# Context sums, centring and bias adds move between engines at the head of a gated block kernel

## The edit

The context arrives token-first, as full rows, and TensorE sums it with products of one column (a context tile as the stationary operand, a column of ones moving) into PSUM bank 7; ScalarE copies the 16 columns out. The channel-first context of the core's own batch is a separate small input that is read later. ScalarE, not GpSimd, adds the negative mean to x. GpSimd adds the bias rows of blocks 0, 1, 2, 3, 5 and 7, VectorE those of 4 and 6; for that ScalarE copies the rows of blocks 0 and 2 to SBUF too. The second chunk of x is issued ahead of the query weight (`w0`), TensorE takes four transposes before the mean of the weight, and VectorE the statistics of the second chunk before the centring of the weight. VectorE's and ScalarE's order over the blocks changes a little.

```diff
-        ctxT = ubuf[:, 0:KD * N].rearrange("p (k n) -> p k n", k=KD)
+        ctx_all = ubuf[:, 0:NT * D].rearrange("p (t d) -> p t d", d=D)
+        rbE = gbuf[:, 2560:3072].rearrange("p (b e) -> p b e", b=2)
...
+        POOL_BIAS = (0, 1, 2, 3, 5, 7)
+        DVE_BIAS = (4, 6)
+        BIAS_COPIES = ("even", 0, 1, 2, 3)
+
+        def bias_added(engine, b):
+
+            if b in POOL_BIAS:
+                engine.wait_ge(a_odd, POOL_BIAS.index(b) + 1)
+            else:
+                engine.wait_ge(a_even, DVE_BIAS.index(b) + 1)
...
             def ctx_load(i):
-                c = slice(N // 2 * i, N // 2 * (i + 1))
-                sp.dma_start(ctxT[:, :, c], ctx_in[:, :, c]).then_inc(ld_ctx[i], 16)
+                c = slice(NT // 2 * i, NT // 2 * (i + 1))
+                sp.dma_start(ctx_all[:, c], a["ctx"][:, c]).then_inc(ld_ctx[i], 16)
             x_load(0)
+            x_load(1)
             sp.dma_start(w0, a["L0_xattn_WT"]).then_inc(ld_w0, 16)
-            x_load(1)
             ctx_load(0)
...
-            sp.dma_start(keysT, a["ctxT"].rearrange("(k p) n -> p k n", p=P)[:, :, 0:S]).then_inc(ld_kv, 16)
-            sp.dma_start(kvals, a["ctx"]).then_inc(ld_kv, 16)
+            sp.dma_start(keysT, a["ctxT"]).then_inc(ld_kv, 16)
+            sp.dma_start(kvals, a["ctx"][:, 0:TB]).then_inc(ld_kv, 16)
...
-                pool.wait_ge(a_turned, 2 * h + 2)
-                for t in range(4 * h, 4 * h + 4):
-                    nc.gpsimd.tensor_scalar(x[:, t, :], x[:, t, :], negm[:, t:t + 1], 1.0, ALU.add, ALU.mult).then_inc(a_xm, 1)
...
-            def add_bias(i):
-
-                b = 2 * i + 1
-                pool.wait_ge(a_rbB, i + 1)
+            def add_bias(b):
+
+                row = rbB[:, b // 2, :] if b % 2 else rbE[:, b // 2, :]
+                pool.wait_ge(a_rbB, BIAS_COPIES.index((b // 2) if b % 2 else "even") + 1)
                 pool.wait_ge(a_c0, b + 1)
                 nc.gpsimd.tensor_tensor(xc[:, tiles(b), :], xc[:, tiles(b), :],
-                                        rbB[:, i, :].unsqueeze(1).to_broadcast([P, TB, D]), ALU.add).then_inc(a_odd, 1)
+                                        row.unsqueeze(1).to_broadcast([P, TB, D]), ALU.add).then_inc(a_odd, 1)
...
-            add_bias(0)
-            add_bias(1)
-            add_bias(2)
-            add_bias(3)
+            for b in POOL_BIAS:
+                add_bias(b)
...
             a_stats(0)
+            a_stats(1)
...
-            a_stats(1)
             a_stats(2)
...
             def a_largest(b):
-                if b % 2 == 0:
+                if b in DVE_BIAS:
...
-                    dve.wait_ge(a_even, i + 1)
-                else:
-                    dve.wait_ge(a_odd, b // 2 + 1)
+                bias_added(dve, b)
...
             a_largest(0)
             weight_clip(0, wg)
-            a_largest(2)
             a_product_in(6)
             a_largest(1)
             a_product_in(7)
+            a_largest(2)
...
-            def context_sum(b):
-
-                act.wait_ge(ld_ctx[b // 4], 16)
-                for k in range(KD):
-                    nc.scalar.activation(ctxT[:, k, cols(b)], ctxT[:, k, cols(b)], ACT.Copy, accum_out=csum[:, k, b:b + 1])\
-                        .then_inc(a_csum, 1)
+            def centre(h):
+
+                act.wait_ge(a_var, h + 1)
+                for t in range(4 * h, 4 * h + 4):
+                    nc.scalar.activation(x[:, t, :], x[:, t, :], ACT.Identity, bias=negm[:, t:t + 1]).then_inc(a_xm, 1)
...
-            for b in range(4):
-                x_turned(b)
-            context_sum(0)
-            context_sum(1)
+            x_turned(0)
+            x_turned(1)
+            x_turned(2)
+            x_turned(3)
+            centre(0)
+            nc.scalar.copy(selr[:], sel8[:]).then_inc(tanh_sel_ready, 1)
+            centre(1)
             x_turned(4)
             x_turned(5)
-            context_sum(2)
-            context_sum(3)
+            centre(2)
             x_turned(6)
             x_turned(7)
-            for b in range(4, NB):
-                context_sum(b)
-            nc.scalar.copy(selr[:], sel8[:]).then_inc(tanh_sel_ready, 1)
+            act.wait_ge(a_csmm, 2)
+            nc.scalar.copy(csum[:], ps[:, 7, 0:KD * NB].rearrange("p (k b) -> p k b", k=KD)).then_inc(a_csum, 1)
+            centre(3)
             weight_round(0, wg)
+
+            def bias_out_even():
+
+                act.wait_ge(a_sel, 1)
+                nc.scalar.copy(rbE[:], bank2(6)).then_inc(a_rbB, 1)
...
+            bias_out_even()
             bias_out(0)
...
-            for b in (2, 1, 3, 4, 5, 6, 7):
+            for b in range(1, NB):
                 squares(b)
...
-            pe.wait_ge(ld_w0, 16)
-            for k in range(KD):
-                ins = mm(ps[:, 5, 0:D], ones[:], w0[:, k, :], start=(k == 0), stop=(k == KD - 1))
-            ins.then_inc(a_wmean, 1)
...
             a_turn(3)
+            pe.wait_ge(ld_w0, 16)
+            for k in range(KD):
+                ins = mm(ps[:, 5, 0:D], ones[:], w0[:, k, :], start=(k == 0), stop=(k == KD - 1))
+            ins.then_inc(a_wmean, 1)
             pe.wait_ge(a_w0, 1)
             a_product(0)
...
+            def context_sum(i):
+
+                pe.wait_ge(ld_ctx[i], 16)
+                for b in range(NB // 2 * i, NB // 2 * (i + 1)):
+                    for k in range(KD):
+                        for t in range(TB):
+                            ins = mm(ps[:, 7, k * NB + b:k * NB + b + 1], ctx_all[:, TB * b + t, k * P:(k + 1) * P], ones[:, 0:1],
+                                     start=(t == 0), stop=(t == TB - 1), skip_group_check=True)
+                ins.then_inc(a_csmm, 1)
+
             for b in range(1, 4):
...
                 a_product(b)
-
-            pe.wait_ge(a_csum, KD * NB)
+                if b > 1:
+                    context_sum(b - 2)
+
+            pe.wait_ge(a_csum, 1)
             pe.wait_ge(a_c0, 2)
...
-            pe.wait_ge(a_even, 2)
+            pe.wait_ge(a_rbB, 1)
             weight_turn(wg, 0, WG_BANK[0])
...
-            pe.wait_ge(a_rbB, NB // 2)
-            pe.wait_ge(a_even, NB // 2)
+            pe.wait_ge(a_rbB, len(BIAS_COPIES))
+            pe.wait_ge(a_even, len(DVE_BIAS))
             largest(1, 1, 0, 7)
```

More of the change, by code:

```diff
@@ L207, in gated_block_kernel @@
         dv = sem("dv")
-        a_wmean = sem("a_wmean"); a_w0 = sem("a_w0"); a_csum = sem("a_csum"); a_rbmm = sem("a_rbmm"); a_rb = sem("a_rb")
+        a_wmean = sem("a_wmean"); a_w0 = sem("a_w0"); a_csum = sem("a_csum"); a_csmm = sem("a_csmm"); a_rbmm = sem("a_rbmm"); a_rb = sem("a_rb")
         a_sel = sem("a_sel"); a_rbB = sem("a_rbB"); a_var = sem("a_var"); a_rstd = sem("a_rstd"); a_xm = sem("a_xm")
@@ L282, in _ @@
         def _(sp):
-            ctx_in = a["ctxT"].rearrange("(k p) n -> p k n", p=P)
             def x_load(h):
@@ L1032, in squares @@
             def squares(b):
[L1033 to L1036, removed]
+                bias_added(act, b)
                 for t in range(TB * b, TB * b + TB):
@@ L1678 @@
         xr, cr = (np.roll(v[n], -c, axis=0) for n in ("x", "ctx_1024"))
-        own = {"x": rows(xr.reshape(N, D)), "ctx": rows(cr[0]), "ctxT": cr.reshape(N, D).T}
+        own = {"x": rows(xr.reshape(N, D)), "ctx": rows(cr.reshape(N, D)), "ctxT": rows(cr[0].T)}
         maps.append({f"in_{k}": np.ascontiguousarray(w) for k, w in {**shared, **own}.items()})
```

## The computation

```python
def _L0_xattn_ref(x1, x2, W, b):                     # x1: layer-normed x, x2: ctx_1024, both (8, 256, 256)
    W1 = W[:, :256]; W2 = W[:, 256:]
    part1 = jnp.einsum('bld,ed->ble', x1, W1)
    part2 = jnp.einsum('bld,ed->be', x2, W2) / x2.shape[1]
    return part1 + part2[:, None, :] + b

x = x + jnp.tanh(g_xattn[0]) * _L0_xattn_ref(_layernorm(x), ctx_1024, L0_xattn_W, L0_xattn_b)
# next: _layernorm(x), then act_qdq, whose scale is max(|x|) over all batches / 32767
x = x + jnp.tanh(g_ffn[0]) * _L0_ffn_ref(_layernorm(x), L0_ffn_w_gate, L0_ffn_w_up, L0_ffn_w_down)
```

## The kernel as it stood

| what | value |
|---|---|
| time, median of 3 runs | 255.74 us (255.42 to 267.64) |
| time of the profiled execution | 254.41 us |
| its span, slowest core (core 2) | 252.6 us (248.3 to 252.6 over the cores) |
| busy share of the span | PE 80%, PE weight load 67%, DVE 73%, ACT 56%, POOL 49% |
| DMA, first 14 us / 14 to 27 us | 249 / 273 GB/s, busy share 0.78 / 0.88 |
| DVE busy, 27 to 36 us / 36 to 52 us | 8.79 of 9 us / 14.22 of 16 us |
| PE busy, 36 to 52 us | 6.92 of 16 us |
| granted clock, share of full speed, 14 to 27 / 27 to 36 / 36 to 52 us | 1.00 / 0.81 / 0.67 |

### One profiled run, no edit

The page is one execution under the profiler, slowest core; times in us unless marked ns, Lnnn a source line. Parts: engine busy times, 40 slices in busy tenths (PEclk is TensorE's granted clock), DMA queues, the critical chain, the costliest instruction groups (busy, mean ns, idle before and its releaser), DMA issues.

```text
span 252.6 us, 3139 instructions; the slowest of 8 cores (248.3 to 252.6 us)
## 1 busy us (share of the span) xinstructions
PE 201.9 (80%) x1054; PEld 168.8 (67%) x1054; DVE 183.3 (73%) x395; ACT 142.4 (56%) x258; POOL 124.0 (49%) x117
## 2 busy tenths in 40 slices
PE   0597694289999999999917157498699999989994
PEld 0496482178788877888805057377577697979994
DVE  0594799789997547999999598835746365785565
ACT  2175467448798656999991797403016336045551
POOL 5178355600648007991000699600299945664341
PEclk9999797569999999999986858779869999999999
DMA  4999530000000000000059970000000120000001
GB/s 145 327 276 305 168 104 1 0 0 0 3 0 0 3 0 1 0 0 3 0 133 334 335 279 0 0 3 0 1 0 0 65 83 0 3 0 0 4 0 42
DMA packets 7183, 16.52 MB, mean 65 GB/s; under 512 B 2264, under 2 KB 4864, under 8 KB 6656
## 3 DMA queue, kind: packets, MB, share of 16 engines
q1 hardware_dynamic: 6864, 16.32, 20.4%
q10 hardware_dynamic: 304, 0.01, 0.1%
HBM read 15.28 MB, written 1.05 MB: 65 GB/s over the span
## 4 chain that ended last, share of the span: by engine, by line
PE 38%; DVE 32%; DMA 9%; issue 7%; ACT 6%; POOL 5%; SPq 2%; DVEq 0%; POOLq 0%; ACTq 0%
PE ps L1223 17%; DMA gbuf<-in_L_ffn_w_gate 9%; DVE gbuf L741 6%; DVE sigbuf L735 4%; PE ps L1449 3%; ACT ps L1148 3%; PE ps L1236 3%; POOL w2l L473 3%; DVE amx L718 2%; DVE ubuf L772 2%; DVE sigbuf L560 2%; PE ps L1499 2%; DVE sigbuf L650 1%; POOL rs L364 1%; DVE wabs L504 1%
## 5 line engine op out<-in xcount | busy, mean ns | idle before, releaser
L1223 PE MATMUL ps<-xqh,wTh 128*128 128x512 f32 x94 | 37.6, 400 | 0.0
L1223 PE MATMUL ps<-xql,wTh 128*128 128x512 f32 x94 | 36.7, 391 | 0.0
L1223 PE MATMUL ps<-xqh,wTl 128*128 128x512 f32 x94 | 36.6, 390 | 0.0
L1236 PE MATMUL ps<-ones,ident 128*128 128x128 f32 x138 | 20.9, 314 | 8.0 <-DVE amx L772 8.0
L1236 PEld LDWEIGHTS ps<-ones,ident 128*128 128x128 f32 x138 | 20.0, 228 | 8.7 <-DVE amx L772 8.2
L430 POOL TENSOR_SCALAR ubuf<-ubuf,cup 128x1536 f32<-128x1536 f32 (+2 forms) x9 | 12.5, 1417 | 26.7 <-DVE cup L765 26.7
L660 DVE TENSOR_REDUCE amx<-gbuf 128x1 f32<-128x512 f32 x24 | 15.7, 681 | 8.4 <-ACT gbuf L1065 8.4
L424 POOL TENSOR_SCALAR gbuf<-gbuf,sg 128x2048 f32<-128x2048 f32 x5 | 13.9, 2801 | 15.1 <-DVE sg L725 15.1
L1223 PEld LDWEIGHTS ps<-xql,wTh 128*128 128x128 f32 x94 | 17.6, 188 | 3.8
L1223 PEld LDWEIGHTS ps<-xqh,wTh 128*128 128x128 f32 x94 | 17.7, 188 | 3.4
L1223 PEld LDWEIGHTS ps<-xqh,wTl 128*128 128x128 f32 x94 | 17.7, 188 | 3.3
(11 more groups left out here) (318 smaller groups left out, 565.4 us busy)
## 6 DMA issues: line engine op xcount, KB each, us to landing
xwbuf<-in_L_ffn_ff_w SPq DMA_DIRECT2D x2, 2048.0 KB, 19.2
x<-in_x SPq DMA_DIRECT2D x4, 512.0 KB, 10.6
ubuf<-in_ctxT SPq DMA_DIRECT2D x2, 1024.0 KB, 15.3
xwbuf<-in_L_ffn_q_w SPq DMA_DIRECT2D x1, 1024.0 KB, 8.6
xwbuf<-in_L_ffn_o_w SPq DMA_DIRECT2D x1, 1024.0 KB, 10.9
gbuf<-in_L_ffn_w_gate SPq DMA_DIRECT2D x1, 768.0 KB, 21.7
ubuf<-in_L_ffn_w_up SPq DMA_DIRECT2D x1, 768.0 KB, 19.8
ubuf<-in_L_ffn_w_down SPq DMA_DIRECT2D x1, 768.0 KB, 24.2
```

The costliest lines, as they stand in the source:

```text
L1223: ins = mm(out_, w[w_], v[v_], start=start and n == 0, stop=stop and n == 2, skip_group_check=True)
L1236: mm(ps[:, bank_, 0:P], ident[:], ones[:], start=True, stop=True, skip_group_check=True)
```

## Timing with the edit

New time over old: 1.049, so slower.

The changed kernel takes 268.6 us (median of 4, 266.75 to 272.76), the kernel before 256.01 us on the same chip. The ratio is 1.049, with a 95% interval of 1.042 to 1.056: 4.9% slower, 12.6 us, where 256.1 us was forecast and 257.9 us was the end of the range. Times are medians of all executions, while the ratios leave out those in which the cores of one die or of both ran slow, such as the 272.76 us here and the 275.0 us in the last experiment.

The account below looks back on a forecast made before the run. The prediction took the chain up to the scale of x as the bound, mostly on VectorE after the gate weight, with GpSimd ending last; 0.4 us added to the kernel before gave 256.1 us, range 254.2 to 257.9.

Parts of the forecast that it names:

- some copying: Before the product of the context sums: copying, added to 4.8 us more work against 3.3 us idle; no size given.
- idle time taken away: TensorE ahead of the product of the context sums: 3.3 us of idle time would absorb part of the added work.
- The sums cost 3.8 us: Context sums on TensorE: 32 one-column products cost about 3.8 us, since eight two-column products took 0.95 us.
- TensorE runs at the speed of its earlier rows: Two products behind the product of the sums: may run at the speed of an earlier 3.62 us group of sixteen.
- The query weight costs about 1 us: TensorE's first weight product: about 1 us later, as the query weight lands behind a second x chunk; transposes fill the wait.
- The bias rows come 0.3 to 0.6 us later: Bias rows behind the context sums: 0.3 to 0.6 us later, as VectorE looks at the product only at about 30 us.
- Six adds on GpSimd take 8.9 us and end last: GpSimd's bias adds: six at 1.49 us, about 35.5 to 44.4 us; statistics then end near 49.3 us, last of the engines.
- The strongest way to the other side: Head of the kernel: sums hide wholly, gate weight lands 1.5 us sooner and the chain moves with it: 254.2 us.
- Everything behind the scale of x is the same: After 50.7 us of the span: both kernels are the same, so earlier gains or losses reach the end almost one to one.

Follow-up runs that it names:

- the last experiment: Changed kernel with both the order of the head and the context sums on ScalarE put back: 257.28 us against 254.75 us for the kernel before, ratio 1.011.

## Review

### Why the forecast of no change was wrong

**The main cause.** The change moved the context sums to TensorE, which is the engine that everything waits for in that stretch. With the sums alone put back on ScalarE the kernel took 259.6 us (1.015 of the kernel before), against 268.6 us (1.049) for the whole change: about 9 of the 12.6 us. The forecast failed at two terms: it priced these sums at 3.8 us where they took 7.8, and it put the fall of TensorE's clock at nothing, which made the products around them up to twice as long. With the order of the head alone put back (query weight ahead of the second chunk of x, its mean ahead of the transposes) it took 264.0 us (1.030); with both back, 257.3 us (1.011). The parts overlap: 3.4 and 1.9 points come back one by one, 3.8 together.

Core 2 shows the account, from the start of TensorE's first weight product, 14.21 us before and 15.70 us after, to the product of the context sums, 27.20 and 38.10 us:

| term | forecast | traces of core 2 |
|---|---|---|
| first weight product starts later | +1 us | +1.5 us (15.70 - 14.21) |
| from it to the third product, low clock after the wait | 0 | +3.4 us (9.48 against 6.05) |
| the sums, with the copy of their result | +4.4 us (3.8, and 0.6 for "some copying") | +7.9 us (3.68 and 4.21) |
| fourth product, low clock behind the first sums | 0 | +1.4 us (3.30 against 1.89) |
| idle time taken away | -3.3 us | -3.3 us |
| product of the sums starts later | +2.1 us (29.3 instead of 27.2 us) | +10.9 us |

Point by point:

- *The sums cost 3.8 us.* Half of what they took. The row it was read from, "128x2 x8, 0.95 us", is four products in the program: each fp32 product appears as two instructions. The program's 32 sums are 64 instructions and took 3.82 and 3.96 us. This term alone turns a hidden cost into one that shows.
- *TensorE runs at the speed of its earlier rows.* Wrong, and the step that mattered next. The forecast (the two products behind the sums at the speed of an earlier group of sixteen, 3.62 us) used lengths read at the full clock and priced no change of clock. Even in the kernel before those two took 4.98 us. The granted clock was 0.60 from 15.7 to 24.2 us, after a wait of 2.69 us, and 0.72 and 0.64 from 30.5 to 45.5 us, with hardly any wait. With ten useless products in the 2.69 us wait the clock stayed at 1.00 and the first product took 1.89 or 1.99 us on all cores, instead of 2.48 to 3.78 us on seven of eight. The Trainium skill, "TensorE: Matmul & The Clock Gate", Part 1, says that the clock gate follows how busy the engine has been recently, with 1.2 GHz after idleness; the first low stretch agrees on seven cores, and on the eighth the same wait was followed by 1.00. The second low stretch came with the engine busy by the profile: 33 instructions in 3.59 us without a gap, and then 7.34 of 7.6 us. With the same number of sums made 64 columns wide, the clock was 1.00 there and the next weight product took 1.95 us on all cores instead of 2.61 to 3.66. There the measurement decides: the clock fell with no idle time of TensorE in the profile, behind products that moved one column each.
- *The query weight costs about 1 us.* The mechanism was right, the size (1.5 us came of it) a little low. What was missed is the dependence: with the transposes ahead of the mean of the weight, TensorE has nothing left to do while VectorE centres the weight, and that wait lowers its clock. With the order put back the wait was gone on every core, and on the slowest one the clock stayed at 1.00 up to the end of the first sums.
- *The bias rows come 0.3 to 0.6 us later.* They came 12.0 us later (first selector product at 45.49 instead of 33.46 us): 10.9 us from above and 1.1 us because the products between took 1.87 and 5.65 us, against 1.41 and 4.98. VectorE, which was to hide some of it, stood idle for 9.65 us.
- *Six adds on GpSimd take 8.9 us and end last.* Right: 8.59 us without a gap. From the first selector product to the scale of x it was 15.41 us (15.60 before); with the old split of the adds put back alone it was 14.4 us on every core. So the adds cost about 1 us in the changed kernel, not the 12.
- *The strongest way to the other side* was a gate weight that lands 1.5 us sooner. It did land sooner, at 22.3 us instead of 26.9 us on core 2 and at a median of 22.6 us instead of 25.2 us over the cores, and with the context loaded channel-first again, for the sums on ScalarE, at 25.0 us. But the chain did not move with it: VectorE had waited 4.43 us for this weight before; now it waited 3.93 us for TensorE's slow second weight product and began on the gate weight only at 27.29 us.
- *Everything behind the scale of x is the same.* Right to about 1 us: the product that gives the scale came 11.84 us later, and the core's span grew by 10.8 us.

Not settled: each cause in microseconds by itself. Both low-clock stretches vary from core to core, and removing the first one alone (ten useless products in the wait, 1.050 of the kernel before) changed no time, because the second one then grew: the second group of sums took over 6.8 us on five of eight cores, where the changed kernel had one such core. Why it takes twice as long on one core and not on another stays open. With sums of 64 columns the bias rows came 3.9 us sooner (median of the cores) and the kernel took 264.8 us, but its ratio of 1.043 (1.034 to 1.051) overlaps the change's own, 1.042 to 1.056, so what this gains in the time is not settled. The last 1.1% with sums and order both back fits a ScalarE that both centres x and sums the context (product of the sums at a median of 29.0 us against 27.0 us); it wasn't taken apart further.

### What to carry to other kernels

Before work is moved to an engine because it has a gap, add up that engine's whole stretch from its first start to the result that others wait for: a gap of 3.3 us doesn't take in 7.8 us. Count a product by the trace's instructions and not by the program's (an fp32 product was two here), and price TensorE's work at both levels of its clock: here the products behind a new wait and behind a run of one-column products took up to twice as long (3.78 and 3.66 us against 1.89). If a sum must be made with TensorE, try more columns than needed: here 64 columns took as long as one (3.68 and 3.63 us), with the engine's weight loads busy all the time in both, and the clock stayed at 1.00.

### What the hardware showed that was not expected

- The granted clock fell while TensorE was busy. Behind 32 one-column instructions in 3.6 to 3.9 us the next weight product took 2.61 to 3.66 us on the eight cores, against 1.89 us ahead of them; behind 32 instructions of 64 columns it took 1.95 us on all eight. With the old order of the head, three cores kept 1.97 us there and slowed only behind the second group.
- The one-column instructions themselves took 3.63 us in a group at full clock and 6.83 us at the low clock, though they move one column each: their weight loads took 192 ns each at full clock and 333 ns at the low one (a load overlaps the one before it).
- On core 2 a wait of 2.69 us was followed by 8.5 us at a mean clock of 0.60; on core 7 of the same run it was followed by 1.00.
- Removing one low-clock stretch changed the next one: with ten useless products in that wait the second group of sums took over 6.8 us on five cores, where in the changed kernel it took 3.77 to 4.00 us on seven and 6.83 us on one.
